# Attention and ternary feed forward on eight cores: the feed forward weight loads of the second pass issued from SyncE's queue in place of GpSimd's

## The chip, the cores and the metric

The kernel is one program that runs on all 8 cores of one Trainium2 chip. Each core has a TensorE (PE, matrix products), a VectorE (DVE), a ScalarE (ACT), a GpSimd (POOL) and a SyncE (SP, which here only issues DMAs), each with its own instruction stream; they meet at semaphores. The metric is the device time of the slowest core in microseconds (us).

## The reference

```python
x = L0_attn_x                                   # [1, 16384, 1024] f32
x = x + layernorm(attention(layernorm(x)))      # one head, d = 1024, softmax(q k^T / 32) v
x = x + layernorm(ffn(layernorm(x)))            # 1024 -> 4096 -> gelu -> 1024
# both layers of ffn are "bitlinear":
w_scale = clip(mean(abs(W)), 1e-5)              # one number per weight matrix
Wq = clip(round(W / w_scale), -1, 1) * w_scale  # ternary weights
x_scale = clip(max(abs(x), axis=-1), 1e-5)
xq = clip(round(x * 127 / x_scale), -128, 127) * x_scale / 127
y = xq @ Wq.T + b
```

## The kernel before

Each core owns 2048 of the 16384 rows as queries and attends to all rows. The work is a sequence of 128 units, numbered `u`. A unit is one pair of query tiles (2 x 128 rows) against one block of 1024 keys. Four pairs (`pr`) share a block (`bb = u // 4`). Units 0 to 63 are the first pass (query tiles 0 to 7, in which normalised rows and keys are also made and stored to DRAM), units 64 to 127 the second pass (query tiles 8 to 15), in which SP loads keys (`load_k`, 896 KB each) and values (`load_v`, two of 1 MB) back from DRAM.

Inside a unit PE computes the scores by seven block products (`scores`, line 981), turns the two exponentiated tiles of the unit before (`turn_p`, line 991, into the PSUM bank `tb`), and multiplies the turned tiles of the unit before by the values (`values`, line 1063, 32 matmuls). `turn_p(u, 0)` stands in `scores(u + 1)` behind the first two products. DVE combines the products into the scores `cb`, takes the maxima and writes the bias `nbm` (`end_combine`, line 1375). ACT takes the exponential of `cb` into `pb` (line 1756). GpSimd keeps the sums and writes `dnb` (line 603), from which ACT makes the rescaling factor `alpha` (line 1660).

Threaded through units 69 to 123 is the preparation of the feed forward weights, 64 pieces of 128 x 1024 f32 (512 KB), each of which goes through the three buffers `wst` twice:

* First round (units 70 to 95): `weight_load(w)` fills a buffer, and ACT sums absolute values in `weight_abs` (line 1665).
* Second round (units 97 to 123): `weight_load(64 + w)` fills it again, DVE rounds it to f16 in `weight_round(w)` (lines 1398 and 1403), ACT writes it as fp8 into one of two buffers `w8` in `weight_fp8(w)` (line 1673), and SP stores that to DRAM (line 839, `w_scr<-w`, 128 KB).

`pieces(first, u)` gives the pieces that unit `u` handles: two and three by turns, counted from `first` (70 or 97). DVE rounds `pieces(97, u)` at the very end of its unit `u`, behind three evictions of `values`; ACT and SP handle `pieces(97, u - 1)` in their unit `u`. ACT does so between `alpha` and the exponentials. So ACT has three pieces in units 99, 101, ..., 121, and two in the units between. The waits that bind them:

```python
# weight_load(n), second round (n >= 67): the buffer of piece w-3 (w = n - 64) has been rounded
g.wait_ge(d_rw, n - 66)
# weight_fp8(w): the store of piece w-2 from the same w8 buffer has landed
if w >= 2:
    a.wait_ge(w8_st[w % 2], 16 * (w // 2))
# SP, for w in pieces(FIRST_TERN, u - 1): the store
s.wait_ge(a_w8, w + 1)
s.dma_start(out=w_dst(w), in_=w8[w % 2][:]).then_inc(w8_st[w % 2], 16)
```

The third piece of a unit of three therefore waits in ACT for the store of the first of the same three. The order of SP's stream in a unit of the second pass is: one key load, in every fourth unit the value loads, the query tile (units 61 to 64 alone), the stores of fp8 pieces. The first key load of a block (units with `u % 4 == 3`) waits for the unit's last product, the value loads (`u % 4 == 1`) for the end of `values` two units back. The order of GpSimd's stream is: the weight loads for unit `u + 1`, the sums of unit `u - 1`, `dnb` of unit `u`.

After unit 127 come the feed forward layers over 16 tiles; they need all stored pieces.

Of the kernel before, what the change touches and what calls it, by code (L numbers as in the profile page):

```python
# [24 lines left out]
NT_ALL = S_TOT // P  # L25
# [10 lines left out]
FIRST_ABS, FIRST_TERN = 70, 97  # L36


def pieces(first, u):

    k = u - first
    if k < 0:
        return range(0)
    return range(min(64, k * 5 // 2), min(64, (k + 1) * 5 // 2))
# [7 lines left out]
def build_program():  # L52
# [22 lines left out]
    with ExitStack() as ctx:  # L75
# [18 lines left out]
        def at(name, shape, dtype, off):  # L94
            return nc.alloc_sbuf_tensor_at(name, list(shape), dtype,
                                           offset=off).ap()
# [32 lines left out]
              for i in range(2)]  # L129

        wst = [at(f"wst{i}", [P, E], F32, R_X + (4 + 4 * i) * KIB)
               for i in range(3)]
# [131 lines left out]
        def sem(name):  # L264
            return ctx.enter_context(nc.semaphore(name))
# [32 lines left out]
        a_xs = sem("a_xs")  # L298
# [29 lines left out]
        wl_ld = [sem(f"wl_ld{i}") for i in range(3)]  # L328
        a_ab = sem("a_ab")
# [4 lines left out]
        d_rw = sem("d_rw")  # L334
# [32 lines left out]
        def prod(u, k):  # L367

            return 7 * u + (1, 6, 5, 7, 2, 3, 4).index(k) + 1
# [5 lines left out]
        def w_src(w):  # L375
            if w < 32:
                c, q = w // 4, w % 4
                return w1t[c * P:(c + 1) * P, q * E:(q + 1) * E]
            return w2t[(w - 32) * P:(w - 31) * P, :]
# [53 lines left out]
        with nc.Block() as block:  # L433
# [3 lines left out]
            def _(g):  # L437
# [7 lines left out]
                for c in range(EC):  # L445
                    g.dma_start(out=bqc[:, c:c + 1],
                                in_=bq_in[c * P:(c + 1) * P].rearrange(
                                    "(p o) -> p o", o=1)).then_inc(bqc_ld, 16)
# [79 lines left out]
                def last_key_sum(p):  # L528

                    k = kb[p // 4 % 2][:, p % 4]  # L530
                    g.tensor_tensor(out=k[:, HI:HI + 4, :],
                                    in0=k[:, LO + 4:LO + 8, :],
                                    in1=k[:, T2:T2 + 4, :], op=ALU.subtract
                                    ).then_inc(t_ok, 1)
# [20 lines left out]
                                    in1=q[:, S2:S2 + 4, :], op=ALU.subtract  # L555
                                    ).then_inc(qs_ok, 1)

                def weight_load(n):

                    if n < 3:  # L560
                        g.wait_ge(a_xs, NT_ALL)
                    elif n < 67:
                        g.wait_ge(a_ab, n - 2)
                    else:
                        g.wait_ge(d_rw, n - 66)
                    g.dma_start(out=wst[n % 3][:], in_=w_src(n % 64)  # L566
                                ).then_inc(wl_ld[n % 3], 16)

                def row_sum(u):

                    bb, pr = u // 4, u % 4
# [23 lines left out]
                def max_step(u):  # L595

                    bb, pr = u // 4, u % 4
                    if bb % 16 == 0:
                        return
                    g.wait_ge(d_nb, u + 1)  # L600
                    if rescaled(u) > 1:
                        g.wait_ge(a_al, rescaled(u) - 1)
                    g.tensor_tensor(out=dnb[:], in0=nbm[:, bb % 2, pr, :],
                                    in1=nbm[:, (bb + 1) % 2, pr, :],
                                    op=ALU.subtract).then_inc(g_dn, 1)
# [18 lines left out]
                    last_key_sum(p)  # L624

                for u in range(NU):
                    for w in pieces(FIRST_ABS, u + 1):
                        weight_load(w)
                    for w in pieces(FIRST_TERN, u + 1):
                        weight_load(64 + w)  # L630
                    if u:
                        row_sum(u - 1)
                    max_step(u)
                    if 2 <= u < 58:
                        ln_columns(u + 6)
                    if 3 <= u < 59:
                        key_sums(u + 5)
                        last_key_sum(u + 5)
                    if 61 <= u < 65:
                        query_sums(1, u - 61)  # L640
                    if u == 123:
                        g.wait_ge(d_rw, 64)
                        for i in range(2):
                            g.wait_ge(zn_st[i], 64)
                        for c in range(EC):
                            g.dma_start(out=wv[:, c, :],
                                        in_=wvt[c * P:(c + 1) * P, :]
                                        ).then_inc(wv_ld, 16)
                    if u == 125:
                        g.wait_ge(pv, 4 * 124)  # L650
                        g.dma_start(out=bv[:],
                                    in_=bv_in.partition_broadcast(P)
                                    ).then_inc(bb_ld, 16)
                        g.dma_start(out=b2[:],
                                    in_=b2_in.partition_broadcast(P)
                                    ).then_inc(bb_ld, 16)
# [54 lines left out]
            def _(s):  # L711
# [58 lines left out]
                def store_zn(u, i):  # L770
# [2 lines left out]
                    s.dma_start(out=zn_scr[2 * k + i], in_=zn[u // 64][i][:]  # L773
                                ).then_inc(zn_st[i], 16)

                def load_zl(t):
                    s.wait_ge(zn_st[t % 2], 16 * (t // 2 + 1))
                    if t >= 2:
                        s.wait_ge(t_mm, turn["z", t - 2] + 1)
                    else:  # L780
                        s.wait_ge(pv, 4 * 124)
                    s.dma_start(out=zl[t % 2][:], in_=zn_scr[t]
                                ).then_inc(zl_ld[t % 2], 16)

                for c in range(4):
                    s.dma_start(
                        out=wq_f[:, 2 * c:2 * c + 2, :],
                        in_=wq_in[2 * c * P:(2 * c + 2) * P, :].rearrange(
                            "(d p) e -> p d e", d=2)).then_inc(wq_ld[c], 16)
                    s.dma_start(  # L790
                        out=wk_f[c][:, :, 0:512],
                        in_=wk_in[2 * c * P:(2 * c + 2) * P, 0:512].rearrange(
                            "(d p) e -> p d e", d=2)).then_inc(wk_ld[0][c], 16)
                for c in range(4):
                    s.dma_start(
                        out=wk_f[c][:, :, 512:1024],
                        in_=wk_in[2 * c * P:(2 * c + 2) * P,
                                  512:1024].rearrange(
                            "(d p) e -> p d e", d=2)).then_inc(wk_ld[1][c], 16)
# [16 lines left out]
                for u in range(NU):  # L816
                    if 3 <= u < 59:
                        if 10 <= u + 7 < 64:
                            load_x(u + 7)
                        store_xn(u + 5)  # L820
                        if u > 3:
                            store_k(u + 4)
                    if u == 59:
                        store_k(63)
                    if 59 <= u < 123:
                        load_k(u + 5)
                    if u >= 61 and u % 4 == 1 and (u + 3) // 4 < NB:
                        load_v((u + 3) // 4)
                    if 61 <= u < 65:
                        pr = u - 61  # L830
                        s.wait_ge(prod_mm, prod(u - 1, 4))
                        if pr == 0:
                            for i in range(8):
                                s.wait_ge(gq_st[i], 32)
                        s.dma_start(out=qa[:, pr, 0:16, :], in_=gq_scr[:, pr]
                                    ).then_inc(q_ld[pr], 16)
                    for w in pieces(FIRST_TERN, u - 1):
                        s.wait_ge(a_w8, w + 1)
                        s.dma_start(out=w_dst(w), in_=w8[w % 2][:]
                                    ).then_inc(w8_st[w % 2], 16)  # L840
                    if u == 124:
                        for i in range(2):
                            s.wait_ge(w8_st[i], 16 * 32)
                        s.wait_ge(prod_mm, prod(u - 1, 4))
                        for c in range(EC):
                            s.dma_start(out=w1[:, c, :], in_=w1_scr[c]
                                        ).then_inc(w1_ld, 16)
                    if u >= 62 and (u - 2) // 4 % 16 == 15:
                        store_zn(u - 2, 0)
                        store_zn(u - 2, 1)  # L850
                    if u == 125:
                        load_zl(0)
                        load_zl(1)


                load_zl(2)
                s.wait_ge(d_c21, NU)
                for i in range(2):
# [3 lines left out]
                for c in range(EC):  # L862
                    s.dma_start(  # L863
                        out=w2[:, 4 * c:4 * c + 4, :],
                        in_=w2_scr[4 * c:4 * c + 4].rearrange("t p e -> p t e")
# [1014 lines left out]
```

## Time and profile before

| | |
|---|---|
| median of 3 runs | 2578.79 us (2576.74 to 2581.36) |
| profiled execution, its own time | 2582.22 us |
| its span, slowest core (core 0) | 2580.6 us |
| spans of the other cores | 2556.4 to 2574.5 us |
| TensorE busy in the span | 2488.3 us (96%) |
| VectorE, ScalarE, GpSimd busy | 67%, 57%, 27% |
| DMA moved | 381.65 MB, mean 148 GB/s |

Times are read on the slowest core, from its first instruction. "Busy" of TensorE comes from modelled ends of pipelined matmuls, so it tells where the engine has no gap and not how fast it works. The profiled execution is 3.4 us above the median of the runs.

### The profile page before, as it was taken

The numbers are of one execution on the slowest core, as the hardware profiler recorded it, in microseconds if no ns is written. First come the engines' busy times: TensorE is split into PE (matmuls) and PEld (weight loads), VectorE is DVE, ScalarE is ACT, GpSimd is POOL, SyncE is SP. The second block draws the span as 40 slices with busy tenths as digits, with TensorE's granted clock in tenths as the row PEclk, the third lists the DMA queues.
The fourth block names the chain that finished last, engine by engine and source line by source line (L and its number), as shares of the span: only waits on it lengthen the run. The fifth ranks groups of instructions, "written<-read, shape, count | busy, mean of one in ns | idle before, by whom it ended". The sixth has DMA issues, their size and how long they took to land.

```text
span 2580.6 us, 48111 instructions; the slowest of 8 cores (2556.4 to 2580.6 us)
## 1 busy us (share of the span) xinstructions
PE 2488.3 (96%) x14276; PEld 1236.4 (48%) x14276; DVE 1734.1 (67%) x2659; ACT 1477.9 (57%) x1930; POOL 708.2 (27%) x1310
## 2 busy tenths in 40 slices
PE   6999999999999999999999999999999799999997
PEld 3445555555555555444444444444444344444443
DVE  4367777777777776766666667767776555555653
ACT  4446666666666665446556645545553455556653
POOL 2733444434434442301111101111111122222221
PEclk8999999999999999999999999999999899999999
DMA  9525555455455554435655545656656310110000
GB/s 285 160 87 179 170 161 187 157 170 180 157 182 167 162 188 150 155 129 175 223 199 211 208 143 194 215 188 198 201 167 173 124 42 34 42 42 30 37 17 25
DMA packets 126763, 381.65 MB, mean 148 GB/s; under 512 B 18096, under 2 KB 30384, under 8 KB 126384
## 3 DMA queue, kind: packets, MB, share of 16 engines
q1 hardware_dynamic: 106384, 308.31, 35.8%
q0 software_dynamic: 20128, 70.27, 9.0%
q8 instruction: 124, 2.03, 0.3%
q14 instruction: 127, 1.04, 0.1%
HBM read 265.29 MB, written 115.34 MB: 147 GB/s over the span
## 4 chain that ended last, share of the span: by engine, by line
PE 89%; DMA 4%; ACT 3%; issue 2%; SPq 1%; DVE 1%; ACTq 0%; POOLq 0%; DVEq 0%; POOL 0%
PE Z L1063 31%; PE X L981 28%; PE dn L1150 9%; PE up L1132 8%; PE tb L991 8%; DMA w_scr<-w 3%; PE gb L953 2%; PE pj L1108 2%; ACT pb L1756 1%; DMA wk_f<-wk_in 1%; PE mb L911 1%; SPq L863 1%; DMA zn_scr<-zn 0%; ACT pt L1685 0%; PE ts L937 0%
## 5 line engine op out<-in xcount | busy, mean ns | idle before, releaser
L1063 PE MATMUL Z<-vb,pt 128*128 128x512 f16 x4096 | 924.6, 379 | 0.0
L981 PE MATMUL X<-kb,qa 128*128 128x512 f16 x3584 | 844.1, 381 | 2.8 <-DVE cb L1346 1.3
L1063 PEld LDWEIGHTS Z<-vb,pt 128*128 128x128 f16 x4096 | 396.2, 98 | 457.5 <-issue 1.9
L981 PEld LDWEIGHTS X<-kb,qa 128*128 128x128 f16 x3584 | 340.6, 98 | 372.9 <-issue 17.3
L1756 ACT ACTIVATE pb<-cb,nbm,sc 128x1024 f16<-128x1024 f32 x256 | 316.4, 1236 | 277.8 <-DVE nbm L1375 238.6
L1310 DVE SCALAR_TENSOR_TENSOR z_acc<-z_acc,alpha,Z 128x512 f32<-128x512 f32 x480 | 358.1, 746 | 121.2 <-PE Z L1063 112.5
L1685 ACT COPY pt<-tb 128x1024 f16<-128x1024 f16 x256 | 258.9, 1011 | 232.5 <-PE tb L991 232.5
L1132 PE MATMUL up<-w,xqt 128*128 128x512 fp8e4 x1024 | 235.7, 384 | 1.6 <-ACT xqt L1712 1.6
L1150 PE MATMUL dn<-w,hqt 128*128 128x512 fp8e4 x1024 | 225.9, 379 | 0.0
L991 PE MATMUL tb<-ident,pb 128*128 128x128 f16 x2048 | 158.2, 221 | 34.0 <-ACT pb L1756 29.4
L1351 DVE TENSOR_TENSOR cb<-wb,X 128x512 f32<-128x512 f32 x128 | 88.1, 688 | 151.7 <-PE X L981 151.7
L991 PEld LDWEIGHTS tb<-ident,pb 128*128 128x128 f16 x2048 | 135.7, 99 | 100.5 <-issue 47.0
L1357 DVE TENSOR_REDUCE mxc<-cb 128x1 f32<-128x1024 f32 x128 | 156.2, 1220 | 32.1 <-DVE cb L1351 32.1
L1693 ACT COPY kb<-tb 128x1024 f16<-128x1024 f16 x112 | 113.3, 1012 | 84.1 <-PE tb L991 84.1
L1366 DVE TENSOR_REDUCE mxc<-cb 128x1 f32<-128x1024 f32 x128 | 155.1, 1211 | 0.1
L1132 PEld LDWEIGHTS up<-w,xqt 128*128 128x128 f16 x1024 | 99.2, 99 | 115.3 <-issue 8.4
L1605 ACT ACTIVATE vb<-xst,lnb,rstd 128x1024 f16<-128x1024 f32 x128 | 151.5, 1236 | 4.6 <-POOL lnb L481 4.5
L1150 PEld LDWEIGHTS dn<-w,hqt 128*128 128x128 f16 x1024 | 99.1, 98 | 113.6
L1336 DVE TENSOR_TENSOR u<-p1s,X 128x512 f32<-128x512 f32 x128 | 87.9, 687 | 76.9 <-PE X L981 55.3
L1519 DVE SCALAR_TENSOR_TENSOR ob<-dn,s,b 128x1024 f32<-128x1024 f32 x16 | 20.5, 1284 | 161.4 <-PE dn L1150 161.4
L1489 DVE SCALAR_TENSOR_TENSOR hf<-up,s,b 128x512 f32<-128x512 f32 x128 | 93.3, 748 | 43.4 <-PE up L1132 41.0
L566 POOL DMA_DIRECT2D wst<-w2t x64 | 39.3, 614 | 297.9 <-DVE w L1398 156.7
(155 smaller groups left out, 2760.0 us busy)
## 6 DMA issues: line engine op xcount, KB each, us to landing
xst<-x_in SPq DMA_DIRECT2D x64, 1024.0 KB, 6.4
k_scr<-kb SPq DMA_DIRECT2D x64, 896.0 KB, 8.8
kb<-k_scr SPq DMA_DIRECT2D x64, 896.0 KB, 7.8
xn_scr<-vb SPq DMA_DIRECT2D x64, 512.0 KB, 7.2
vb<-xn_scr SPq DMA_DIRECT2D x32, 1024.0 KB, 8.0
wst<-w1t POOLq DMA_DIRECT2D x64, 512.0 KB, 6.4
wst<-w2t POOLq DMA_DIRECT2D x64, 512.0 KB, 5.8
w_scr<-w SPq DMA_DIRECT2D x64, 128.0 KB, 4.4
```

The lines of the kernel that those rows point to most:

```text
L981: mm = pe.matmul(bank[:], q[:, a + c, :], k[:, :, c, :], start=(first and c == 0), stop=(last and c == 3), skip_group_check=not first)
L991: mm = pe.transpose(tb[:, c, :], tile[:, c * P:(c + 1) * P], ident[:])
L1063: mm = pe.matmul(Z[n % 3][:], pt[i][:, kt, :], vb[:, vslot(bb, kt), cs], start=(kt == 0), stop=(kt == EC - 1))
L1132: mm = pe.matmul(up[n % 3][:], xqt[t % 2][:, e_, :], w1[:, e_, j * 512:(j + 1) * 512], start=(e_ == 0), stop=(e_ == EC - 1))
L1150: mm = pe.matmul(dn[:, cs], hqt[:, c, :], w2[:, c, cs], start=(c == 0), stop=(c == HC - 1))
L1310: v.scalar_tensor_tensor(out=zs[:, cs], in0=zs[:, cs], scalar=alpha[:, u % 4, i:i + 1], in1=Z[n % 3][:], op0=ALU.mult, op1=ALU.add).then_i ...
L1357: v.reduce_max(out=mxc[:, 0:1], in_=cb[0][:], axis=AX)
L1366: done(v.reduce_max(out=mxc[:, 1:2], in_=cb[1][:], axis=AX))
L1605: a.activation(out=vb[:, lo + i, :], in_=xst[b][:, i, :], func=AF.Identity, bias=lnb[:, r, i:i + 1], scale=rstd[:, r, i:i + 1]).then_inc(a ...
L1685: a.copy(out=pt[i][:], in_=tb[:]).then_inc(a_tb, 1)
L1693: a.copy(out=kb[bb % 2][:, p % 4, 8 * i:8 * i + 8, :], in_=tb[:]).then_inc(a_tb, 1)
L1756: a.activation(out=pb[i][:], in_=cb[i][:], func=AF.Exp, bias=nbm[:, bb % 2, pr, i:i + 1], scale=sc[:], accum_out=rsum[:, u % 2, i:i + 1]). ...
```

## The change

The 128 weight loads are issued by SP. In SP's unit `u` those for unit `u + 1` stand behind the key load, the value loads and the query tile and ahead of the stores of fp8 pieces. Their waits, buffers, sources and semaphores stay the same; GpSimd's stream loses them.

```diff
@@ gpsimd
-                def weight_load(n):
-
-                    if n < 3:
-                        g.wait_ge(a_xs, NT_ALL)
-                    elif n < 67:
-                        g.wait_ge(a_ab, n - 2)
-                    else:
-                        g.wait_ge(d_rw, n - 66)
-                    g.dma_start(out=wst[n % 3][:], in_=w_src(n % 64)
-                                ).then_inc(wl_ld[n % 3], 16)
...
                 for u in range(NU):
-                    for w in pieces(FIRST_ABS, u + 1):
-                        weight_load(w)
-                    for w in pieces(FIRST_TERN, u + 1):
-                        weight_load(64 + w)
                     if u:
                         row_sum(u - 1)
                     max_step(u)
@@ sync
+                def weight_load(n):
+
+                    if n < 3:
+                        s.wait_ge(a_xs, NT_ALL)
+                    elif n < 67:
+                        s.wait_ge(a_ab, n - 2)
+                    else:
+                        s.wait_ge(d_rw, n - 66)
+                    s.dma_start(out=wst[n % 3][:], in_=w_src(n % 64)
+                                ).then_inc(wl_ld[n % 3], 16)
...
+                    for w in pieces(FIRST_ABS, u + 1):
+                        weight_load(w)
+                    for w in pieces(FIRST_TERN, u + 1):
+                        weight_load(64 + w)
                     for w in pieces(FIRST_TERN, u - 1):
                         s.wait_ge(a_w8, w + 1)
                         s.dma_start(out=w_dst(w), in_=w8[w % 2][:]
```

## Rows read from the trace of the kernel before

**Rows 1.** Windows: stretch, its length, each engine's busy us (count), PEclk, DMA share, GB/s.

```profile
1100.00:1520.00 420.00, 420.00 (x2303) 205.00 (x2302) 268.44 (x368) 239.32 (x397) 53.87 (x153) 1.00 0.54 186
1560.00:1910.00 350.00, 323.19 (x1715) 152.74 (x1713) 258.03 (x384) 186.27 (x260) 53.59 (x125) 0.98 0.65 204
```

**Rows 2.** Waits, 1560 to 1930 (PE) and 1535 to 1932 (ACT, POOL): total, times, longest.

```profile
PE tb L991 <- ACT pb L1756: 25.2, 12, 3.9
...
ACT w L1673 <- DMA w_scr<-w: 85.3, 13, 8.8
...
POOL wst L566 <- DVE w L1398: 303.8, 25, 17.1
```

**Rows 3.** Timeline of one unit of three pieces (start, us, engine, what, idle before).

```profile
1701.50 0.75 DVE L1398 TENSOR_SCALAR w<-wst,winv 128x1024 f16<-128x1024 f32 x1
...
1704.33 0.19 POOL L603 TENSOR_TENSOR dnb<-nbm 128x2 f32<-128x2 f32 x1
...
1707.11 2.18 ACT L1673 ACTIVATE w<-w,c_unround 128x1024 fp8e4<-128x1024 f16 x2
...
1708.34 11.28 SPq L839 DMA_DIRECT2D w_scr<-w  x3
...
1712.15 0.22 DVE L1375 SCALAR_TENSOR_TENSOR nbm<-mxc,nsc,nbm 128x2 f32<-128x2 f32 x1
...
1715.48 0.75 DVE L1398 TENSOR_SCALAR w<-wst,winv 128x1024 f16<-128x1024 f32 x1
...
1718.08 1.15 ACT L1673 ACTIVATE w<-w,c_unround 128x1024 fp8e4<-128x1024 f16 x1 [8.79 <-DMA w_scr<-w]
1719.13 1.22 ACT L1756 ACTIVATE pb<-cb,nbm,sc 128x1024 f16<-128x1024 f32 x1
...
1720.70 0.61 PE L991 MATMUL tb<-ident,pb 128*128 128x128 f16 x8 [3.87 <-ACT pb L1756]
```

**Rows 4.** Timeline, first and last of the twelve such units: second rounding, first exponential.

```profile
1564.38 0.75 DVE L1398 TENSOR_SCALAR w<-wst,winv 128x1024 f16<-128x1024 f32 x1
1565.91 1.23 ACT L1756 ACTIVATE pb<-cb,nbm,sc 128x1024 f16<-128x1024 f32 x1
...
1902.98 0.75 DVE L1398 TENSOR_SCALAR w<-wst,winv 128x1024 f16<-128x1024 f32 x1
1906.22 1.23 ACT L1756 ACTIVATE pb<-cb,nbm,sc 128x1024 f16<-128x1024 f32 x1
```

**Rows 5.** DMA issues around 1708.4, 1804.9, 1728.0: count, KB, us to landing.

```profile
w_scr<-w SPq DMA_DIRECT2D x1, 128.0 KB, 9.7
w_scr<-w SPq DMA_DIRECT2D x1, 128.0 KB, 6.2
w_scr<-w SPq DMA_DIRECT2D x1, 128.0 KB, 1.8
```

**Rows 6.** DMA issues: all key loads; POOL's at 1716.8, 1750.3; SP's from 2040.

```profile
kb<-k_scr SPq DMA_DIRECT2D x64, 896.0 KB, 7.8
...
wst<-w2t POOLq DMA_DIRECT2D x1, 512.0 KB, 5.1
wst<-w2t POOLq DMA_DIRECT2D x1, 512.0 KB, 6.3
xr<-x_in SPq DMA_DIRECT2D x1, 512.0 KB, 3.4
zl<-zn_scr SPq DMA_DIRECT2D x1, 256.0 KB, 3.6
```

**Rows 7.** Timeline: one key load's issue; the next `alpha` behind two of the waits.

```profile
1741.81 0.32 SPq L744 DMA_DIRECT2D kb<-k_scr  x1
...
1572.11 0.22 ACT L1660 ACTIVATE alpha<-dnb 128x2 f32<-128x2 f32 x1
...
1726.64 0.21 ACT L1660 ACTIVATE alpha<-dnb 128x2 f32<-128x2 f32 x1
```

**Rows 8.** Windows, columns as in the first group: after the wait that ends at 1720.7.

```profile
1722.00:1724.00 2.00, 2.00 (x7) 0.63 (x5) 1.38 (x2) 1.05 (x2) 0.00 (x0) 0.50 0.88 240
```

## The prediction, made before the changed kernel was run

> **What bounds the kernel now.** I read the stretches first. While ACT sums absolute values of the weights (1100 to 1520 us) TensorE is busy for all of 420.00 us; while pieces are rounded, written as fp8 and stored (1560 to 1910 us) it is busy for 323.19 of 350 us [rows 1]. The first stretch has nothing to give but something to lose; the second already has holes. The waits name them: in the second stretch TensorE waits twelve times, 25.2 us in all, for the exponential `pb`, and ScalarE thirteen times, 85.3 us in all, for the landing of a stored fp8 piece [rows 2].
>
> The timeline of one unit of three pieces shows how the two hang together [rows 3]. ScalarE writes two pieces from 1707.11 us, SP stores the first of them at 1708.34 us, and the third piece needs that store's buffer: it starts at 1718.08 us, when the store has landed. The bias `nbm` for the exponential was ready at 1712.37 us, but the exponential stands behind the third piece and starts at 1719.13 us. TensorE, which had run out of other work 3.87 us before, turns `pb` from 1720.70 us. So in each of twelve units the end is set by this chain: issue of the store, its landing, one fp8 piece, exponential, TensorE. Any delay of the store's issue is paid in full. GpSimd is not on it: it waits 303.8 us for roundings ahead of its loads [rows 2], but what it then owes (`dnb`, at 1704.33 us) is out 2 to 3 us ahead of the `alpha` that reads it, which stands directly ahead of the fp8 pieces of 1707.11 us [rows 3].
>
> **The change part by part.**
>
> *GpSimd loses 128 issues and their waits.* They lie beside full or ScalarE-bound TensorE work and no one waits for GpSimd there. Gain: 0. With that cover gone, all that could be won is TensorE's 25.2 us of waits [rows 2].
>
> *First round, 64 loads on SP.* SP now stays in unit u until ScalarE has summed the piece three back, in the same unit. Behind it are the next key load and, every fourth unit, the value loads. The four key loads of a block are issued in the five units ahead of it, the last at the latest a unit and a half before use (the first and last exponential of rows 4 lie 22 units apart, 15.5 us each; a key load lands 7.8 us after issue [rows 6]), and the values are needed a unit later still. The loads themselves are issued at the same event as before and are used a unit later. Cost 0; the cover is most of a unit, and if it fails TensorE, now full [rows 1], would pay directly.
>
> *Second round, 64 loads on SP: here a wait goes in front of the store.* SP's unit u now reads: key load, value loads, loads for unit u + 1, stores. In a unit of three fp8 pieces there are three loads; the third waits until the second rounding of this same unit is done. VectorE makes that rounding at the end of its unit: it starts at 1715.48 us and ends at 1716.23 us, where the store had gone out at 1708.34 us [rows 3]. Behind the waiting load on SP stand this unit's three stores and the next key load; for the first store waits ScalarE's third piece, for that the exponential, for that TensorE. It is no deadlock, as the rounding needs only pieces that ScalarE has already written.
>
> The new start of the exponential, counted from the end R of the second rounding. The load's own issue takes 0.32 us (that of a key load [rows 7]) and seeing the two events about 0.1 us each (a store went out 0.08 us behind its piece's end: 1708.34 against 1707.11 + 1.15 us [rows 3]): the store is issued at R + 0.5. It lands L later. The fp8 piece and the start of the exponential take 1.1 us more (1718.08 less the 0.08 us of seeing it, to 1719.13 us [rows 3]), call it 1.14. New: R + 1.64 + L. Before: 1565.91 against R = 1565.13 us in the first of the twelve units, 1906.22 against 1903.73 us in the last [rows 4]; over the first eleven the exponential starts at R + 1.01 on average (from R - 0.25 to R + 2.90). Each of these eleven loses L + 0.63 us.
>
> *The size of L.* The trace has the store alone on its queue at 1.8 us, behind a key load at 6.2, and behind value loads at 9.7 us [rows 5]. In the changed kernel it is behind two weight loads, 1.6 and 0.4 us older. GpSimd's later load of such a pair lands 5.1 to 6.3 us after issue; SP's load of the same 512 KB with an idle chip lands in 3.4 us, and 256 KB directly behind it in 3.6 us [rows 6]. GpSimd's figure less about 1 us for SP's faster start is 4.6 us; less the 0.4 us by which the store is younger, plus about 1 us for the bytes of the two stores that go out together, L = 5.2 us. Bounds: 3.6 us below [rows 6], 9.7 us above [rows 5]. It is nearest to the pair of weight loads, since key and value loads of the unit were issued ten or more us earlier.
>
> Here the Trainium skill speaks against the change ("DMA: Bandwidth & Descriptors", Anatomy of one DMA): "any semaphore wait happens on the issuing sequencer before dispatch", so whatever follows on that sequencer waits too. The trace agrees: GpSimd stands at its load for up to 17.1 us in rows 2, and by that rule SP would stand there now; without it the cost would be 0.
>
> *The sum.* Eleven units x (5.2 + 0.63) = 64 us. In the twelfth (unit 121) only two pieces are left to load, so the store is released by the first rounding, 1.2 us earlier, behind one load: with L = 4.7 the exponential starts at 1902.53 + 0.5 + 4.7 + 1.14 = 1908.9 against 1906.22 us [rows 4], 2.7 us. Longer gaps also cost clock: after the 3.87 us wait TensorE's granted clock reads 0.50, that is 1.2 instead of 2.4 GHz, from 1722 to 1724 us [rows 8], and from the exponential to the next `alpha` it takes 7.51 us (1719.13 to 1726.64 us) instead of 6.20 us (1565.91 to 1572.11 us, where the exponential was only 0.8 us behind R) [rows 3, 4, 7]. This 1.3 us is paid in four of the twelve units now; I expect all twelve, since every wait grows by L + 0.63: 8 x 1.3 = 10 us (bounds 0 and, at twice the price, 21). Sum: +77 us.
>
> *What else could be late.* In the units of two pieces the stores also go out later, at R + 0.5. The next unit's first fp8 piece, which needs one of them, runs 4.9 us behind that R today (1707.11 against 1701.50 + 0.75 us [rows 3]) and would run at about R + 5.7; two pieces then end at R + 7.9, ahead of `nbm` (R + 10.1). Cost 0 up to L of about 7; above that VectorE's roundings and the third piece still hide it until L of 11. The next key load follows the third store, as before.
>
> The profiled execution, 2582.22 us, becomes 2659 us. It was 3.4 us above the median, 2578.79 us, which becomes 2656 us.
>
> **The rivals.**
>
> 1. *The queue is fuller than the pair of loads (slower still).* SP's queue now carries every byte of the second pass. If the value loads (2 MB) are not through when the weight loads go out, L is near 9.7 us [rows 5]: 11 x 10.3 + 7 + 10 to 21 = 130 to 141 us, 2709 to 2720 us. For it: the stores that ScalarE waited for landed only after 6.2 to 9.7 us [rows 5]. Against: they were issued about 8 us earlier in the unit (1708.34 against R + 0.5 = 1716.73 us [rows 3]), nearer to those loads. If it holds only in every second unit, the time stays inside my range.
>
> 2. *The store overtakes (slower, by less).* If the store's bytes do not wait for the loads ahead of it, L is 1.8 to 2.2 us: 11 x 2.8 + 0 to 10 = 31 to 41 us, 2610 to 2620 us. Against: the store issued behind the key load landed no earlier than the 6.2 us in rows 5.
>
> 3. *The issuing queue does not matter (no change).* The loads' bytes are the same, on the same 16 DMA engines, released by the same events; if SP's waits are met by the time it comes to them, only 0.4 us an issue moves, off the path: 2579 us, within 5. It decides if the second rounding ends ahead of ScalarE's first piece in the unit. In the rows it ends 9 us after it starts (1716.23 against 1707.11 us [rows 3]). The Trainium skill has this as a rule (same page, Issuing engines are not separate DMA queues): several issuing engines "only save the time on the sequencer". By it the time would be 2579 us; rows 2 show that the sequencer's time is up to 17.1 us here.
>
> 4. *Faster: the store's landing shrinks.* If GpSimd's loads are what makes the store take 6.2 us and more and it could still be issued where it is now, it would land in about 2 us, ahead of `nbm`; TensorE's 25.2 us [rows 2] and four clock losses would go: -30 us, 2549 us. It decides if the issue stays ahead of R - 7 (landing and third piece take 3 us, `nbm` is ready at R - 3.9). Against it is the order of SP's stream.
>
> **How the numbers follow.** The forecast (L between 3.6 and 8) 0.80; rival 1 0.08; rival 2 0.05; rival 3 0.04; rival 4 0.03. With L = 3.6 and no clock term: 11 x 4.23 + 1.6 = 48 us, 2627 us. With L = 8 and half again the clock term: 11 x 8.63 + 6 + 15 = 116 us, 2695 us. I give 2622 to 2700 us, which leaves out rivals 1 to 4. A measurement of this kernel can tell about 0.2%, 5 us, from no change. Slower by over 0.2%: forecast and rivals 1 and 2, 0.93. Within: 0.04. Faster: 0.03.
>
> **What the profile after would show.** ScalarE's wait for the landing of stores up from 85 us to about 150 us in 12 or 13 times; TensorE's waits for `pb` between 1560 us and the end of the pieces up from 25 to about 90 us, still twelve; each first store of a unit of three issued 0.5 us after the second rounding and landing in about 5 us; GpSimd's wait for roundings gone, one of the same size in SP's queue; the stretch of absolute values still without a gap. A wait for keys, values or `wst` on TensorE, VectorE or ScalarE would make me wrong, as would stores issued ahead of the roundings.

## The result, and the profile after

The changed kernel is slower: 1.0416 times the time of before, 95% interval 1.0393 to 1.0438. With 2577.8 us as the median of before in this comparison that is +107 us (+101 to +113). The forecast was +77 us, with a range of 2622 to 2700 us; the changed kernel's median is 2685.5 us, so the time lies inside the range and 26 us above the point forecast. The profiled execution took 2685.54 us, its slowest core 2683.9 us. One of the changed kernel's four executions (2960.59 us) was slowed by a lower clock on one half of the chip, and such executions are left out of every median and ratio here and below.

The windows of the changed kernel, for the stretches of [rows 1] (columns as there):

```profile
1100.00:1520.00 420.00, 420.00 (x2309) 205.22 (x2308) 266.11 (x366) 241.83 (x401) 16.68 (x85) 1.00 0.54 184
1560.00:1910.00 350.00, 270.61 (x1382) 128.88 (x1381) 207.53 (x310) 150.22 (x208) 10.61 (x54) 0.89 0.50 156
```

The first round of loads costs nothing: TensorE has no gap there, as before. In the second stretch it is busy for 270.6 of 350 us, where it was 323.2 [rows 1]. The waits of the changed kernel from 1530 or 1560 to 2020 us name the hole (who waited, for whom, us in total, times, longest):

```profile
ACT w L1673 <- DMA w_scr<-w: 161.6, 23, 13.8
...
PE tb L991 <- ACT pb L1756: 103.4, 12, 12.3
...
SPq L768 <- DVE w L1398: 283.3, 49, 15.7
```

The same twelve waits of TensorE have grown from 25.2 to 103.4 us, and the wait for roundings that was GpSimd's [rows 2] now stands in SP's queue. One unit of three pieces, from the timeline of the changed kernel:

```profile
1642.08 2.19 ACT L1673 ACTIVATE w<-w,c_unround 128x1024 fp8e4<-128x1024 f16 x2 [1.42 <-DMA w_scr<-w]
1642.12 7.94 SPq L769 DMA_DIRECT2D wst<-w1t  x3
...
1645.58 0.22 DVE L1375 SCALAR_TENSOR_TENSOR nbm<-mxc,nsc,nbm 128x2 f32<-128x2 f32 x1
...
1648.91 0.75 DVE L1398 TENSOR_SCALAR w<-wst,winv 128x1024 f16<-128x1024 f32 x1
...
1650.15 7.10 SPq L839 DMA_DIRECT2D w_scr<-w  x3
...
1655.71 1.15 ACT L1673 ACTIVATE w<-w,c_unround 128x1024 fp8e4<-128x1024 f16 x1 [11.45 <-DMA w_scr<-w]
1656.77 1.23 ACT L1756 ACTIVATE pb<-cb,nbm,sc 128x1024 f16<-128x1024 f32 x1
...
1658.34 1.01 PE L991 MATMUL tb<-ident,pb 128*128 128x128 f16 x8 [8.07 <-ACT pb L1756]
```

ScalarE has the first of its pieces ready at 1643.2 us, but SP is inside its three loads from 1642.12 to 1650.06 us: the third is released by the rounding that ends at 1649.66 us, and the store goes out at 1650.15 us, 0.49 us behind it. It lands 5.5 us later, the third piece and the exponential follow, and TensorE has waited 8.07 us, where [rows 3] has 3.87 us. The DMA issues around 1649.8 and 1650.2 us show the load and the store behind it, with the time to landing:

```profile
wst<-w1t SPq DMA_DIRECT2D x1, 512.0 KB, 5.5
...
w_scr<-w SPq DMA_DIRECT2D x1, 128.0 KB, 5.5
```

### The profile page after: what moved, and what is told of

It reads as the page before. It is cut to its first block, busy times and chain, and to the rows that moved or that the text cites. A ratio compares the mean times of both kernels' runs of the same rounds, so it can differ in the third digit from the quotient of the medians.

```text
span 2683.9 us, 48094 instructions; the slowest of 8 cores (2665.9 to 2683.9 us)
## 1 busy us (share of the span) xinstructions
PE 2503.5 (93%) x14259; PEld 1244.1 (46%) x14276; DVE 1734.2 (65%) x2659; ACT 1479.2 (55%) x1930; POOL 628.3 (23%) x1182
## 4 chain that ended last, share of the span: by engine, by line
PE 88%; DMA 4%; issue 2%; DVE 2%; SPq 2%; ACT 1%; DVEq 0%; POOLq 0%; POOL 0%; ACTq 0%
PE Z L1063 31%; PE X L981 28%; PE dn L1150 8%; PE up L1132 8%; PE tb L991 8%; DMA w_scr<-w 3%; PE gb L953 2%; PE pj L1108 2%; DMA zn_scr<-zn 1%; DMA xst<-x_in 1%; DVE w L1398 1%; ACT pb L1756 1%; SPq L863 1%; SPq L791 1%; PE ts L937 0%
## 5 line engine op out<-in xcount | busy, mean ns | idle before, releaser
L981 PE MATMUL X<-kb,qa 128*128 128x512 f16 x3584 | 856.2, 385 | 3.6 <-DVE cb L1346 1.3
L572 POOL TENSOR_TENSOR lnew<-lsum,alpha 128x2 f32<-128x2 f32 x120 | 23.6, 196 | 655.4 <-ACT alpha L1660 655.4
L1673 ACT ACTIVATE w<-w,c_unround 128x1024 fp8e4<-128x1024 f16 x64 | 70.6, 1144 | 161.6 <-DMA w_scr<-w 161.6
L592 POOL TENSOR_TENSOR dnb<-nbm 128x2 f32<-128x2 f32 x120 | 23.6, 196 | 510.2 <-DVE nbm L1375 510.2
```

Of the source, the lines that this page charges most:

```text
L981: mm = pe.matmul(bank[:], q[:, a + c, :], k[:, :, c, :], start=(first and c == 0), stop=(last and c == 3), skip_group_check=not first)
```

## The experiments

Each kernel was compared with the kernel before on the same chip.

**One round at a time.** First, only the loads of the absolute values on SP; then only those of the roundings. In both the loads of the second round have three semaphores of their own.

```diff
 # SP, first kernel
+for w in pieces(FIRST_ABS, u + 1):
+    weight_load(w)
 # GpSimd keeps
 for w in pieces(FIRST_TERN, u + 1):
     weight_load(64 + w)
 # second kernel: the other way round
```

> Only the 64 loads of the first round (ScalarE's absolute values) are issued by SP; those of the second round stay with GpSimd. Theory (the loss is SP's wait for roundings in front of the fp8 stores): no change from before, 2578 us within 5, TensorE without a gap from 1100 to 1520 us, and its twelve waits for pb still about 25 us. Rival (the fuller or held SP queue makes keys, values and weights late wherever it is): 20 us or more slower than before, with new waits for keys, values or weights in this stretch.

Measured: 0.9996 of the time before (95% interval 0.9970 to 1.0022). The windows and TensorE's waits of this kernel (slowest core):

```profile
1100.00:1520.00 420.00, 420.00 (x2309) 205.23 (x2308) 266.17 (x365) 241.82 (x401) 17.72 (x87) 1.00 0.54 184
...
PE tb L1004 <- ACT pb L1769: 19.3, 10, 3.6
```

There is no gap where the loads moved, and where they did not TensorE's waits are like those of before (11 to 25 us by core). The first round's part is nothing that this comparison can see.

> Only the 64 loads of the second round are issued by SP. Theory: the whole loss, +108 us, within 6 of the changed kernel (2686 us); the first store of each unit of three 0.5 us behind the second rounding. Rival (each round has its share, or the clock and the start-up of the run make part of it): clearly under +95 us.

Measured: 1.0452 (1.0296 to 1.0609). That fits the whole loss (1.0416), but an interval this wide also fits three quarters of it, so the trace decides. TensorE's waits:

```profile
PE tb L1004 <- ACT pb L1769: 103.8, 12, 10.6
```

That is the 103.4 us of the changed kernel. The loss is the second round's.

**The wait without the loads.** GpSimd keeps all loads; SP gets only their waits for roundings.

```diff
 # SP
+for w in pieces(FIRST_TERN, u + 1):
+    if w >= 3:
+        s.wait_ge(d_rw, w - 2)
 for w in pieces(FIRST_TERN, u - 1):
     s.wait_ge(a_w8, w + 1)          # the store of the fp8 piece
```

> The kernel before, all loads on GpSimd, with nothing but SP's waits for the same roundings put in front of its fp8 stores. It tells the wait from the bytes that lie ahead of the store on the same queue. Theory: most of the loss is the wait; the store is issued 0.1 us behind the second rounding and lands in 3 to 5.5 us, as GpSimd's two loads still share the DMA engines with it: exponential at R + 4.2 to R + 6.7 against R + 1.0, 11 x 3.2 to 5.7 us, and the clock term of 8 to 14 us: +45 to +78 us. Rival (the bytes ahead of it on SP's queue are the loss): under +35 us, since the store lands in about 2 us.

Measured: 1.0385 (1.0286 to 1.0483), some +99 us (+74 to +125), above most of what I had expected (+45 to +78). The timeline of one unit, and the DMA issues from 1726.1 to 1726.4 us:

```profile
1725.29 0.75 DVE L1401 TENSOR_SCALAR w<-wst,winv 128x1024 f16<-128x1024 f32 x1
1725.40 0.75 POOL L566 DMA_DIRECT2D wst<-w1t  x1 [10.18 <-DVE w L1401]
1726.16 6.81 SPq L842 DMA_DIRECT2D w_scr<-w  x3
1726.59 0.54 POOL L566 DMA_DIRECT2D wst<-w1t  x1 [0.44 <-issue]
...
1731.42 1.15 ACT L1676 ACTIVATE w<-w,c_unround 128x1024 fp8e4<-128x1024 f16 x1 [10.53 <-DMA w_scr<-w]
1732.48 1.22 ACT L1759 ACTIVATE pb<-cb,nbm,sc 128x1024 f16<-128x1024 f32 x1
```

```profile
w_scr<-w SPq DMA_DIRECT2D x1, 128.0 KB, 5.2
```

The store has no weight load ahead of it on its queue, is even issued ahead of GpSimd's second one, and still lands only after 5.2 us; over the first eleven units the landing takes 5.8 us on average (4.3 to 11.4), against 6.0 us in the changed kernel. So the position in the queue is not what makes the landing long.

**The wait with nothing in flight.** All loads on SP behind the stores, and the same waits in front.

```diff
+for w in pieces(FIRST_TERN, u + 1):
+    if w >= 3:
+        s.wait_ge(d_rw, w - 2)
 # the stores
 ...
+# then the weight loads of both rounds for unit u + 1
```

> All loads on SP behind the stores, and SP's waits for the roundings in front of the stores: the same late issue of the stores (R + 0.1), but no weight load in flight when they go out. It tells what of the landing is the store's own. If the two loads of 512 KB make the landing of 5.8 to 6.0 us long: L about 2.2 us, exponential at R + 3.4, 11 x 2.4 = 27 us and a clock term of 8 to 14 us, +35 to +41 us on before. Rival (a late store lands in 5 to 6 us whatever is in flight): +85 to +100 us.

This comparison was too noisy for a ratio; the trace (core 5) showed landings of 1.7 to 2.4 us in the first eleven units. Once more:

> SP's waits in front of the stores, all loads behind them, again. The first trace had the store landing 1.7 to 2.4 us after a late issue and the exponential at R + 3.2. Theory: +36 to +42 us on before, a ratio of 1.014 to 1.017.

Measured: 1.0196 (1.0180 to 1.0213), +50 us, where I had expected +36 to +42. A unit from the timeline, and the store's landing in the DMA issues from 1784.9 us:

```profile
1784.15 0.75 DVE L1401 TENSOR_SCALAR w<-wst,winv 128x1024 f16<-128x1024 f32 x1
1785.03 3.37 SPq L838 DMA_DIRECT2D w_scr<-w  x3
...
1786.85 1.15 ACT L1676 ACTIVATE w<-w,c_unround 128x1024 fp8e4<-128x1024 f16 x1 [8.88 <-DMA w_scr<-w]
1787.90 1.23 ACT L1759 ACTIVATE pb<-cb,nbm,sc 128x1024 f16<-128x1024 f32 x1
1788.49 1.39 SPq L769 DMA_DIRECT2D wst<-w2t  x3
```

```profile
w_scr<-w SPq DMA_DIRECT2D x1, 128.0 KB, 1.7
```

The store waits for the same rounding, goes out 0.13 us behind it and lands after 1.7 us; the exponential starts at R + 3.0, against R + 7.1 us in the unit of the changed kernel above. TensorE's twelve waits sum to 54.6 us here (49 to 55 us by core), against 98 to 105 us in the changed kernel. So of the +107 us about 50 are the late issue, and the rest, about 57 by the difference of two comparisons, the two weight loads that the same roundings release and that are in flight with the store, from whichever queue. That agrees, with 5.2 and 5.5 us from the two queues, with the Trainium skill ("DMA: Bandwidth & Descriptors", Issuing engines are not separate DMA queues): DMAs of all issuing engines run on the same 16 DMA engines and interleave.

**Stores first.** All 128 loads on SP, but behind the unit's stores.

```diff
+for w in pieces(FIRST_TERN, u - 1):
+    ...                              # the stores
 for w in pieces(FIRST_ABS, u + 1):
     weight_load(w)
 for w in pieces(FIRST_TERN, u + 1):
     weight_load(64 + w)
```

> All 128 loads on SP as in the changed kernel, but behind the fp8 stores of the unit in place of ahead of them. Theory (the order in SP's stream is all of the loss): back to the time before, between 2565 and 2583 us, stores issued about 8 us ahead of the second rounding again. Rival (the issuing queue itself: bytes of keys, values and weights in one queue): still 30 us or more slower than before.

Measured: 1.0030 (0.9987 to 1.0074). One unit from its timeline:

```profile
1812.24 7.43 SPq L835 DMA_DIRECT2D w_scr<-w  x3
...
1818.13 1.15 ACT L1673 ACTIVATE w<-w,c_unround 128x1024 fp8e4<-128x1024 f16 x1 [5.48 <-DMA w_scr<-w]
1819.02 0.75 DVE L1398 TENSOR_SCALAR w<-wst,winv 128x1024 f16<-128x1024 f32 x1
1819.18 1.23 ACT L1756 ACTIVATE pb<-cb,nbm,sc 128x1024 f16<-128x1024 f32 x1
1819.76 1.34 SPq L769 DMA_DIRECT2D wst<-w2t  x3
```

The stores are ahead of the rounding again and the loss is gone, with all 128 weight loads in SP's queue. The order in SP's stream is the cause. For the queue by itself the interval leaves -3 to +19 us, which is not told from nothing.

**Three fp8 buffers.** With a third `w8` buffer ScalarE's third piece waits for a store of the unit before. Tried in the kernel before, in the changed kernel and with the stores first.

```diff
-w8 = [... for i in range(2)]
+w8 = [... for i in range(3)]
 ...                                  # SP stores from w8[w % 3], with w8_st[w % 3]
-if w >= 2:
-    a.wait_ge(w8_st[w % 2], 16 * (w // 2))
+if w >= 3:
+    a.wait_ge(w8_st[w % 3], 16 * (w // 3))
```

> The kernel before with three w8 buffers in place of two, so that ScalarE's third piece waits for a store of the unit before. Theory: TensorE's twelve waits for pb (25 us) and the clock lost behind them (about 5 us) go, 0.988 to 0.992 of the time before, about 2550 us; ScalarE's wait for stores near 0. Rival (something else then holds the exponential): no change.

> The changed kernel with three w8 buffers. Theory (the issue of the loads from SP costs only through the store that ScalarE's third piece waits for): the stores still go out half a us behind the roundings, but of the unit before, so that almost all of the loss goes: within 10 us of the kernel before with three buffers, about 2550 to 2560 us, and faster than before. Rival (the late stores or the single queue cost in another way too): at 2600 us or above.

> All loads on SP behind the stores, with three w8 buffers. Theory: as the kernel before with three buffers within 4 us, about 2550 us; if GpSimd's hold at its loads cost anything behind TensorE's twelve waits, this one is the faster of the two.

These ran in the same noisy comparison as the first try above, which gave no ratio. Their traces had TensorE busy for 359.5 of 360 us from 1540 to 1900 us (core 5), so they were run again:

> The kernel before with three w8 buffers again, on another run of the chip, since the first comparison was too noisy. Its trace had no wait of ScalarE for stores and TensorE busy 359.5 of 360 us. Theory: 0.988 to 0.992 of the time before. Rival (another core or stretch sets the end): no change.

> The changed kernel with three w8 buffers again. Theory: within 4 us of the kernel before with three buffers, since the trace of the first showed TensorE busy 359.5 of 360 us here too; faster than before by 0.5 to 1.2%. Rival (the late stores cost in another way): slower than before.

> All loads on SP behind the stores, three w8 buffers, again. Theory: the same time as the two others with three buffers, within 4 us.

Measured against the kernel before: 0.9918 (0.9891 to 0.9946), 0.9898 (0.9879 to 0.9916), 0.9898 (0.9879 to 0.9916), that is 21 to 26 us faster, all three alike within their intervals. The window of the changed kernel with three buffers, and from its timeline a unit of three pieces:

```profile
1560.00:1910.00 350.00, 349.50 (x1916) 169.14 (x1915) 284.00 (x423) 211.61 (x288) 18.99 (x83) 1.00 0.67 217
```

```profile
1702.99 1.15 ACT L1673 ACTIVATE w<-w,c_unround 128x1024 fp8e4<-128x1024 f16 x1
...
1705.60 2.19 ACT L1673 ACTIVATE w<-w,c_unround 128x1024 fp8e4<-128x1024 f16 x2 [1.46 <-DMA w_scr<-w]
...
1708.45 1.24 ACT L1756 ACTIVATE pb<-cb,nbm,sc 128x1024 f16<-128x1024 f32 x1 [0.66 <-DVE nbm L1375]
```

TensorE is busy for 349.5 of 350 us. SP is still held at its loads and ScalarE still waits for stores (1.46 us here), but those are of the unit before and end ahead of `nbm`, which releases the exponential here. With three buffers the change costs nothing that the comparison can see.

## Why the prediction held, and which sizes were off

*The mechanism* was as predicted: a wait for roundings in front of the stores, behind it the store, the third piece, the exponential and TensorE, in twelve units, all on the second round. The store's issue at R + 0.5 was measured at R + 0.48 to R + 0.53 in ten of the first eleven units and R + 0.73 in the other. The first round's cost was 0, as said (0.9996), and so was GpSimd's gain (1.0030 with all loads off GpSimd and the stores first).

*The size of L was low, in every second unit.* Predicted 5.2 us, measured 6.0 us on average over the eleven units (4.3 to 9.7). The average hides two kinds. In the six units that follow no value loads L was 4.3 to 5.8 us, mean 5.2, as predicted. In the five that follow them it was 5.3 to 9.7 us, mean 7.0, and on each of the other seven cores these five are the slower ones too (means of 6.3 to 7.2 against 5.2 to 5.5 us). The step that failed is the one that left the value loads out because they are issued ten or more us earlier: in the sixth such unit they went out 12 us ahead of the store and were still in flight behind it. The timeline of SP's queue, and the landing of the first value load and of the store:

```profile
1753.79 1.58 SPq L740 DMA_DIRECT2D vb<-xn_scr  x2
...
1765.81 11.33 SPq L839 DMA_DIRECT2D w_scr<-w  x3
```

```profile
vb<-xn_scr SPq DMA_DIRECT2D x1, 1024.0 KB, 13.6
...
w_scr<-w SPq DMA_DIRECT2D x1, 128.0 KB, 9.7
```

That is rival 1 in every second unit, and mostly to a lesser degree; no run leaves the value loads out, so this cause rests on the traces. In the kernel without weight loads in flight the same five units have a mean L of 2.8 us, the other six of 1.9 us. The sum that gave 5.2 us also has terms that no run shows: it takes off 1 us for a faster start of SP's DMAs, but the weight load issued last ahead of the store landed after 6.0 us on average from SP in the changed kernel and after 6.0 us from GpSimd in the kernel with the wait alone. The 1 us added for the stores' bytes made up for it, which is luck. I had also built L from the loads ahead on the same queue; the kernel with the wait alone shows that loads lengthen it from another queue as well (5.8 us), and the one without weight loads in flight that it is 1.7 to 1.9 us in seven of eleven units. The exponential came at R + 7.6 instead of R + 6.8: 11 x 0.8 = 9 us more. The twelfth unit, which also follows value loads, lost 5.3 instead of 2.7 us, as its store landed after 7.3 us.

*The clock term was low.* From the exponential to the next `alpha` the changed kernel takes 7.1 to 8.7 us, mean of twelve 7.7, before 6.2 to 7.6, mean 6.6: 13 us instead of 10. The clock is already at the low level inside the gap and stays there behind it (windows of the changed kernel, before and after TensorE resumes at 1658.34 us; the 0.50 is 1.2 GHz):

```profile
1657.00:1658.00 1.00, 0.00 (x0) 0.00 (x0) 0.00 (x0) 1.00 (x3) 0.00 (x0) 0.50 0.23 79
...
1659.00:1661.00 2.00, 2.00 (x9) 0.88 (x7) 0.69 (x1) 1.69 (x4) 0.00 (x0) 0.50 0.93 351
```

*The units of two pieces.* Their late stores made the next unit's first fp8 piece wait 0.6 to 3.6 us (above: 1.42 us), which the prediction had put at about 1 us and hidden. It is hidden: TensorE still has twelve waits. But ScalarE's waits for stores so became 23, 161.6 us in all, where I had named 12 or 13 and about 150 us, and TensorE's 103.4 us stand against my about 90.

*One core was not enough.* Together the terms give 91 us on core 0: 11 x 6.6 + 5.3 + 13. But core 0's waits for `pb` were the longest before, 25.2 us against 11.2 to 17.5 us on the others, so it had least to lose. Core 5 waited 12.2 us for `pb` before and 98.2 us after. Between the exponentials behind the first and the last third piece, the kernel before on core 5:

```profile
1562.07 1.23 ACT L1756 ACTIVATE pb<-cb,nbm,sc 128x1024 f16<-128x1024 f32 x1
...
1886.94 1.23 ACT L1756 ACTIVATE pb<-cb,nbm,sc 128x1024 f16<-128x1024 f32 x1
```

and the changed kernel on core 5:

```profile
1576.46 1.22 ACT L1756 ACTIVATE pb<-cb,nbm,sc 128x1024 f16<-128x1024 f32 x1
...
1995.02 1.22 ACT L1756 ACTIVATE pb<-cb,nbm,sc 128x1024 f16<-128x1024 f32 x1
```

The stretch grows from 324.9 to 418.6 us, by 93.7; on core 0 it grows from 340.3 [rows 4] to 424.0 us (the changed kernel's last of them starts at 2004.88, its first at 1580.88 us), by 83.7. The spans of the eight cores were 2556 to 2581 us before and are 2666 to 2684 us after. My sum, made on the slowest core, was too small for the others. Over all eight cores TensorE's waits for `pb` grow from 14.6 to 101.6 us on average, and the mean time from the exponential to the next `alpha` from 6.3 to 7.9 us: 87 + 12 x 1.6 = 106 us, where the spans grow by 108.5 us on average. The two terms, taken on all cores, so hold nearly the whole of the +107 us.

*What the profiled pair adds.* Core 0's spans differ by 103.3 us, 12 more than the terms. The first score product (first number behind the durations) came at 129.4 us in the kernel before and at 136.8 us in the changed one:

```profile
L981 PE MATMUL X<-kb,qa x3584: 376/379/634, 129.4 to 1982.3; 128*128 128x512 f16 x200
```

```profile
L981 PE MATMUL X<-kb,qa x3584: 376/379/634, 136.8 to 2082.1; 128*128 128x512 f16 x200
```

Up to there nothing is changed in the program. Over the eight cores the first score product comes at 127.0 to 134.8 us in the kernel before and at 127.3 to 136.8 us in the changed one, 1.3 us later on average. So most of these 7.4 us are the spread of the cores. The other 4.5 us lie near the start of the second round and behind unit 127; what makes them was not tested.

*The rivals.* The full queue happened in part, in the units behind value loads (L of 5.3 to 9.7 us). The overtaking store, the indifferent queue and the shrinking landing did not happen; the experiment with the stores first shows what the indifferent queue would have needed, namely another order. It also bears on the shrinking landing: with no load from GpSimd at all, stores issued early still landed only after 5.4 to 9.4 us.

## What to carry to other kernels

A load waits for its buffer to come free, and on an in-order queue everything behind it waits as well: before moving an issue, compare the time of its last wait with the time at which the instructions behind it go out now, here 8 us earlier. Put the transfer on whose landing someone waits ahead of those that only refill a buffer; and a transfer released by the same event as large loads landed late here, whichever queue they were on. One buffer more made both the order and the queue indifferent, and was worth 1% by itself. And work the sum out on several cores: the slowest one before can be the one that loses least.

## What the runs showed of the hardware that I had not expected

A store of 128 KB landed after 1.7 us with no weight load in flight, after 5.2 us with two GpSimd loads of 512 KB issued 0.8 us before and 0.4 us behind it, and after 5.5 us behind SP's own load of 512 KB: the queue made little difference, the weight loads in flight made 3.5 us and more. Value loads of 2 MB issued 12 us ahead of the store still stretched its landing, to 7.0 us on average against 5.2 us in the units without them.
